# Turning the probabilities and the quantised activations by DMA in a perceiver block

### What does this kernel compute?

```python
x = x + _L0_xattn_ref(_layernorm(x), ctx_1024, Wq, Wkv, Wo, bo)   # 16 heads of 64
x = x + _L0_attn_ref(_layernorm(x), Wq, Wk, Wv, ln_gamma, ln_beta) # 16 heads of 16
x = x + _L0_ffn_ref(_layernorm(x), w1, conv_w, conv_b, w2)
...
attn = softmax(einsum('bhid,bhjd->bhij', q, k) * SCALE)     # cross attention
out = einsum('bhij,bhjd->bhid', attn, v)
...
h = bit_linear(x, w1)        # 256 -> 1024, activations and weights quantised
h = silu(depthwise_conv1d(h))
return bit_linear(h, w2)     # 1024 -> 256, h quantised per row to 8 bits
```

### Which lines change?

The probabilities no longer pass through TensorE and PSUM. GpSimd scales them in SBUF, ScalarE copies them to fp16 (`PH`), GpSimd subtracts to get the low part (`PL`), and one DMA from SBUF to SBUF turns both parts (`DT`), 128 x 1024 fp16 at a time. The quantised activations are turned by a DMA of the same shape in bf16, two per group. There are four buffers for exponents (`NE`), two for the fp16 pairs (`NP`) and four for the turned pairs (`NT`). The events stand in a new order: `PV` runs some steps behind `S`, partly in the next group, and the quantisation of the two weights, whose pieces were spread over the second iteration, stands in two places of it.

```diff
+NE, NP, NT = 4, 2, 4
 ORDER = [
...
+    ("S", 1), ("EX", 1), ("PV", -1), ("CX", 3), ("F1",), ("qp", 1, 1), ("qp", 1, 2), ("qp", 1, 3), ("q", 2),
+    ("out", 3), ("S", 2), ("S", 3), ("RB",), ("S", 4), ("PH", 0), ("PL", 0), ("F1a",), ("X0",), ("F1b",),
+    ("EX", 2), ("EX", 3), ("RC", 1), ("S", 5), ("qp", 2, 0), ("qp", 2, 1), ("EX", 4), ("y", 0), ("F2",), ("PH", 1),
+    ("PL", 1), ("EX", 5), ("DT", 0), ("RC", 2), ("y", 1), ("A1",), ("RC", 3), ("F3", 0), ("PH", 2), ("q", 3),
...
+    ("F3", 2), ("DT", 2), ("qp", 3, 1), ("DT", 3), ("PH", 4), ("PH", 5), ("PL", 4), ("PL", 5), ("S", 8), ("PV", 0),
+    ("PV", 1), ("PV", 2), ("EX", 8), ("DT", 4), ("DT", 5), ("RC", 8), ("F3b", 1), ("X1",), ("Aq",), ("Ak",),
...
+    ("RC", 15), ("F5", 1), ("AX", 1), ("PV", 10), ("XB",), ("qp", 4, 0), ("PV", 11), ("DT", 13), ("PH", 14),
+    ("AT", 1, 0), ("AT", 1, 1), ("PL", 14), ("PH", 15), ("DT", 14), ("PL", 15), ("PV", 12), ("CX", 0),
...
# SyncE
+                    elif k == "DT":
+                        sp.wait_ge(p_low, 16 * i + (e[1] + 1))
+                        sp.sem_inc(sp_passed, 1)
+                        if it.key != 0 or e[1] >= NT:
+                            sp.wait_ge(full, it.pv_full(e[1] - NT))
+                            sp.sem_inc(sp_passed, 1)
+                        sp.dma_start_transpose(pT[:, e[1] % NT].rearrange("p h t (j q) -> p (h t j) q", j=2),
+                                               prob[:, e[1] % NP].rearrange("p h t j k -> p (h t j k)")).then_inc(pT_in[e[1] % NT], 16)
...
+                    elif k == "F5":
+
+                        sp.wait_ge(n_done, 2 * i + (e[1] - 3))
+                        sp.sem_inc(sp_passed, 1)
+                        if e[1] == 0:
+                            sp.wait_ge(full, it.before(n_full, -AFTER_F6[it.key]))
+                            sp.sem_inc(sp_passed, 1)
+                        sp.dma_start_transpose(nT[:, e[1]], nb[:].rearrange("p (k t) -> p k t", k=NM)).then_inc(nT_in[e[1]], 16)
...
# GpSimd
             def scale(idx, slot):
                 pool.wait_ge(rden_done, idx + 1)
-                pool.tensor_tensor(E[:, slot], E[:, slot], rden[:, slot, :].unsqueeze(2).broadcast_to([P, 2, NK]),
-                                   ALU.mult).then_inc(scaled, 1)
+                pool.sem_inc(pool_passed, 1)
+                for j in range(2):
+                    last = pool.tensor_scalar(E[:, slot, :, j, :], E[:, slot, :, j, :], rden[:, slot, j:j + 1], 1.0, ALU.mult, ALU.mult)
+                last.then_inc(scaled, 1)
...
+                    elif k == "PL":
+                        pool.wait_ge(p_high, 16 * i + (e[1] + 1))
+                        flat = lambda t: t.rearrange("p t j k -> p (t j k)")
+                        pool.tensor_tensor(flat(prob[:, e[1] % NP, 1]), flat(E[:, e[1] % NE]), flat(prob[:, e[1] % NP, 0]),
+                                           ALU.subtract).then_inc(p_low, 1)
...
# ScalarE
-                    elif k == "T":
-                        act.activation(pT_hi[:, e[1] % 2], two(bank[:]), ACT.Copy).then_inc(hi_ready, 1)
+                    elif k == "PH":
+                        act.wait_ge(scaled, 16 * i + (e[1] + 1))
+                        if it.key > 0 or e[1] >= NP:
+                            act.wait_ge(*pT_landed(i, e[1] - NP))
+                        flat = lambda t: t.rearrange("p t j k -> p (t j k)")
+                        act.activation(flat(prob[:, e[1] % NP, 0]), flat(E[:, e[1] % NE]), ACT.Copy).then_inc(p_high, 1)
...
                         act.wait_ge(max_done, idx + 1)
+                        if it.key > 0 or (it.key == 0 and e[1] >= NE):
+                            act.wait_ge(p_low, 16 * i + (e[1] + 1 - NE))
...
-                    elif k == "F5":
-                        act.wait_ge(full, it.thru(n_full, e))
-                        act.activation(nT[:, e[1]], bank[:].bitcast(BF16).rearrange("p (k t) -> p k t", k=NM), ACT.Copy).then_inc(moved_a, 1)
# VectorE
-                    elif k == "T":
-                        low(pT_lo[:, e[1] % 2], two(bank[:]), pT_hi[:, e[1] % 2]).then_inc(moved_d, 1)
# TensorE
-                    elif k == "T":
-                        s = e[1]
-                        pe.wait_ge(scaled, 16 * i + (s + 1))
-                        for kt in range(2):
-                            for j in range(2):
-                                last = pe.transpose(bank[:, kt * 256 + j * P:kt * 256 + (j + 1) * P], E[:, s % 2, j, kt * P:(kt + 1) * P], ident[:])
                     elif k == "PV":
-                        s = (e[1] - 1) % STEPS
+                        s = e[1] % STEPS
                         b = s % GB
-                        if e[1]:
-                            whole(("T", s))
-                        else:
-
-                            pe.wait_ge(moved_d, it.thru_last(n_moved_d, ("T", s)))
+                        pe.wait_ge(*pT_landed(i, e[1]))
...
-                    elif k == "F5":
-                        t = e[1]
-                        pe.wait_ge(n_done, 2 * i + (t - 3))
-                        bb = bank[:].bitcast(BF16)
-                        for j in range(NM):
-                            last = pe.transpose(bb[:, j * P:(j + 1) * P], nb[:, j * P:(j + 1) * P], identb[:])
                     elif k == "F6":
-                        pe.wait_ge(moved_a, it.thru(n_moved_a, ("F5", 1)))
+                        for t in range(2):
+                            pe.wait_ge(nT_in[t], 16 * i - 16)
```

More of the change, by code:

```diff
@@ L38 @@
 NBANK = 8
-BANKED = ("S", "T", "PV", "qp", "q", "lnT", "out", "y", "A2", "Aq", "Ak", "Av", "AS", "AT", "APV",
-          "F2", "F3", "F4", "F5", "F6", "WS")
-PAIRED = ("T", "PV", "qp", "q", "lnT", "out", "A2", "Aq", "Ak", "Av", "AT", "F2")
+NE, NP, NT = 4, 2, 4
+BANKED = ("S", "PV", "qp", "q", "lnT", "out", "y", "A2", "Aq", "Ak", "Av", "AS", "AT", "APV",
+          "F2", "F3", "F4", "F6", "WS")
+PAIRED = ("PV", "qp", "q", "lnT", "out", "A2", "Aq", "Ak", "Av", "AT", "F2")
 ORDER = [
[25 rows of a table removed]
[22 rows of a table added]
 ]
@@ L108 @@
 WEIGHTS = {
[1 row of a table removed]
+    (0, 0): [("WQ", 3), ("LW", 0)],
     (0, 2): [("W", 0), ("LW", 1)], (0, 6): [("W", 1), ("LW", 2)], (0, 10): [("W", 2), ("LW", 3)],
[2 rows of a table removed]
+    (1, 0): [("W", 3)],
+}
+QUANTIZE = {
+    ("F4", 1, 1): [("WS", 3), ("WT", 3), ("WU", 3), ("LW", 4), ("W", 4)],
+    ("F6",): [("WS", 4), ("WT", 4), ("WU", 4)],
 }
@@ L116, with last_pv @@
             ("q", 1), ("qp", 0, 2), ("qp", 0, 3), ("WK", 1), ("WQ", 2), ("S", 0), ("C0", 1), ("EX", 0), ("RC", 0),
-            ("C0", 2), ("qp", 1, 0), ("WK", 2), ("WK", 3)]
+            ("C0", 2), ("qp", 1, 0), ("WK", 2), ("WK", 3), ("C0", 3)]
+STEP = ("S", "EX", "RC", "PH", "PL", "DT", "PV")
+def last_pv(c):
+    k = 4 * c + 3
+    return ("PV", k if ("PV", k) in ORDER else k - STEPS)
 def present(e, i):
@@ L123, in present @@
     k = e[0]
[L124 to L129, removed]
+    if k in STEP:
+        return 0 <= i + e[1] // STEPS < NG
     if k in ("qp", "q"):
@@ L148, in events @@
             out.append(e)
-            if e[0] == "T":
+            if e[0] == "DT":
                 out += WEIGHTS.get((i, e[1]), [])
+        elif i == 1:
+            out += QUANTIZE.get(e, [])
     return out
@@ L170, in freed_by_act @@
 def freed_by_act(e):
-    return e[0] in ("S", "F4", "F5")
+    return e[0] in ("S", "F4")
 def n_full(e):
@@ L188, in n_moved_a, with _after @@
 def n_moved_a(e):
-    return {"EX": 1, "F4b": 2, "F5": 1}.get(e[0], 0)
+    return {"EX": 1, "F4b": 2}.get(e[0], 0)
+def _after(l, e):
+    return sum(n_full(x) for x in l[l.index(e) + 1:])
+AFTER_F6 = {2: _after(LISTS[2], ("F6",)), NG - 1: _after(LISTS[2], ("F6",)),
+            NG: _after(LISTS[NG - 1], ("F6",)), NG + 1: _after(LISTS[NG], ("F6",))}
 class Iteration:
@@ L224, in thru, with pv_full @@
         return self.before(f, sum(f(x) for x in self.events[:n + 1]))
+    def pv_full(self, k):
+        if ("PV", k) in self.events:
+            return self.thru(n_full, ("PV", k))
+        return self.thru_last(n_full, ("PV", k + STEPS))
     def bank(self, e):
@@ L252, in bank_free @@
         f = n_moved_a if freed_by_act(own) else n_moved_d
-        return f, it.thru(f, release_event(own))
+        return [(f, it.thru(f, release_event(own)))]
     if it.key < 0:
-        return None
+        return []
     found = {}
@@ L262, in bank_free @@
             found.setdefault(f, []).append(sum(f(y) for y in l[l.index(release_event(x)) + 1:]))
[L263 to L266, removed]
+    return [(f, it.before(f, -min(after))) for f, after in found.items()]
 def program(nc, x, ctx_n, ctx_t, wq, wkT, wv, wo, bo, w2q, w2k, w2v, gamma, beta, w1T, w2T, cw, cb, dist, out):
@@ L302, in program @@
         qp_hi, qp_lo = sb("qp_hi", [P, 2, KD, GB, QH, S], F16), sb("qp_lo", [P, 2, KD, GB, QH, S], F16)
-        E = sb("E", [P, 2, 2, NK], F32)
-        nmax, den, rden = sb("nmax", [P, 2, 2], F32), sb("den", [P, 2, 2], F32), sb("rden", [P, 2, 2], F32)
```

(51 more changed lines are left out.)

### What does the profiler show before the change?

How to read it: one execution, slowest core, us unless ns; L and a number is a source line. 1 busy time by engine, 2 the same in 40 slices (tenths; PEclk the granted TensorE clock), 3 DMA queues, 4 the chain that set the end, 5 groups by cost and what they waited for, 6 DMA issues and landing times.

```text
span 1620.9 us, 45468 instructions
## 1 busy us (share of the span) xinstructions
PE 1523.8 (94%) x16068; PEld 1318.5 (81%) x16068; DVE 1374.7 (85%) x2719; ACT 1195.2 (74%) x2684; POOL 703.5 (43%) x1134
## 2 busy tenths in 40 slices
PE   3889999999999999999999999999999999999843
PEld 2768788888988888888888888898888889888632
DVE  5768989898998989899898989889898989989564
ACT  4666677878777787878777787877778787877433
POOL 3224372734436272543636263453627354353320
PEclk9999999999999999999999999999999999999876
DMA  6221010101101010110102020110101011000000
GB/s 153 73 72 60 21 54 21 60 21 34 35 15 58 21 60 21 41 40 15 47 21 60 21 60 21 34 31 17 60 21 60 21 34 46 15 28 9 14 14 7
DMA packets 59696, 61.40 MB, mean 38 GB/s; under 512 B 5648, under 2 KB 56976, under 8 KB 59536
## 3 DMA queue, kind: packets, MB, share of 16 engines
q1 hardware_dynamic: 59536, 58.92, 12.5%
HBM read 50.51 MB, written 4.19 MB: 34 GB/s over the span
## 4 chain that ended last, share of the span: by engine, by line
PE 89%; DVE 5%; ACT 4%; POOL 2%; issue 1%; SPq 0%; DMA 0%; DVEq 0%; POOLq 0%; ACTq 0%
PE bank L911 53%; PE bank L981 7%; PE bank L956 7%; PE bank L1007 5%; PE bank L1079 3%; PE bank L1051 3%; PE bank L1097 2%; PE bank L1059 2%; PE bank L1086 2%; PE bank L1069 1%; PE bank L1040 1%; PE bank L1024 1%; PE bank L1092 1%; ACT E L617 1%; PE bank L934 0%
## 5 line engine op out<-in xcount | busy, mean ns | idle before, releaser
L503 POOL TENSOR_TENSOR E<-E,rden 128x512 f32<-128x512 f32 x256 | 265.8, 1041 | 560.5 <-DVE rden L717 560.3
L911 PE MATMUL bank<-pT_hi,c_hi 128*128 128x256 f16 x1024 | 279.7, 273 | 9.9 <-ACT E L617 8.2
L911 PE MATMUL bank<-c_hi,qp_hi 128*128 128x256 f16 x1024 | 281.2, 275 | 3.4 <-DVE qp_lo L696 3.2
L911 PE MATMUL bank<-c_lo,qp_hi 128*128 128x256 f16 x1024 | 281.2, 275 | 0.0
L911 PE MATMUL bank<-c_hi,qp_lo 128*128 128x256 f16 x1024 | 281.1, 275 | 0.0
L911 PE MATMUL bank<-pT_hi,c_lo 128*128 128x256 f16 x1024 | 279.4, 273 | 0.0
L911 PE MATMUL bank<-pT_lo,c_hi 128*128 128x256 f16 x1024 | 279.3, 273 | 0.0
L593 ACT ACTIVATE o_hi<-bank 128x512 f16<-128x512 f32 x256 | 153.4, 600 | 143.2 <-PE bank L911 141.1
L617 ACT ACTIVATE E<-bank,nmax 128x256 f32<-128x256 f32 x512 | 238.7, 481 | 15.7 <-DVE nmax L712 15.4
L590 ACT ACTIVATE pT_hi<-bank 128x512 f16<-128x512 f32 x256 | 152.9, 597 | 105.4 <-PE bank L981 105.3
L696 DVE TENSOR_TENSOR o_lo<-bank,o_hi 128x512 f16<-128x512 f32 x256 | 174.7, 687 | 36.5 <-ACT o_hi L593 33.5
(11 more groups left out here) (183 smaller groups left out, 4127.5 us busy)
## 6 DMA issues: line engine op xcount, KB each, us to landing
cst<-in_ctx_n SPq DMA_DIRECT2D x64, 256.0 KB, 2.8
cst<-in_ctx_t SPq DMA_DIRECT2D x64, 256.0 KB, 3.6
xin<-in_x SPq DMA_DIRECT2D x16, 256.0 KB, 3.4
x<-in_x SPq DMA_DIRECT2D x16, 256.0 KB, 3.2
kd<-k SPq DMA_DIRECT2D x128, 32.0 KB, 2.0
out_dram<-yo SPq DMA_DIRECT2D x16, 256.0 KB, 3.0
sT<-in_wq SPq DMA_DIRECT2D x4, 256.0 KB, 8.3
o_hi<-in_wkT SPq DMA_DIRECT2D x4, 256.0 KB, 5.9
```

Source lines behind the costliest of these rows:

```text
L503: pool.tensor_tensor(E[:, slot], E[:, slot], rden[:, slot, :].unsqueeze(2).broadcast_to([P, 2, NK]), ALU.mult).then_inc(scaled, 1)
L911: last = pe.matmul(o, a, b, start=(k == 0), stop=(k == n - 1))
```

### How fast was the old version?

| what | value |
|---|---|
| time, median of 3 runs | 1618.16 us (1616.81 to 1620.47) |
| profiled execution, its time | 1622.69 us |
| its span in the profile | 1620.9 us |
| TensorE matmul busy | 1523.8 us (94%) |
| VectorE busy | 1374.7 us (85%) |
| ScalarE busy | 1195.2 us (74%) |
| GpSimd busy | 703.5 us (43%) |
| hardware DMA queue, share of 16 engines | 12.5% |

### What did the forecast say?

The prediction took TensorE, mostly its matmuls, to bound the loop: 1618 us less 130 us for the removed turns gives 1488, plus 20 us of waits gives 1508 us, with 1478 to 1565 us 8 times in 10.

### Faster or slower?

New time over old: 1.0196, so slower.

| | us |
|---|---|
| before, median of 4 runs | 1617.93 (1616.81 to 1620.47) |
| after, median of 4 runs | 1650.42 (1648.59 to 1651.08) |
| ratio, 95% interval | 1.0196 (1.018 to 1.0212) |
| predicted | 1508 (1478 to 1565) |

The changed kernel is 2% slower. First the page of the changed kernel: busy time of the engines, then the chain that ended last, by engine and by line (this answers to the earlier trace rows).

A forecast was written before the change was run, and what follows sets the result against it.

The forecast's parts named there:

- TensorE sets the pace of the loop: In two 103 us loop stretches TensorE is busy for all 103; work taken off it shortens the chain of waits.
- 130 us for the turns: Removing the turns of probabilities (7% of the chain) and quantised activations (1%) from TensorE saves 8% of 1620.9 us.
- the transposes fit: 288 new transposing DMAs of 256 KB, 4.2 us each, take 1210 us; the order should hide their latency.
- so do the other engines: Per 95 us of new loop, VectorE near 81, ScalarE near 82, GpSimd near 63: none passes TensorE.
- The strongest way to be slower: Transposes on one queue, in order, at 6.2 us each take 1786 us and set the time; slower overall given 0.15.
- 20 us for waits in the new order: TensorE, no longer full, meets some waits in the new order; an estimated 20 us added to the sum.
- The named wait: ScalarE's copy waits for an earlier transpose, as there are only two source buffers; counted within the 20 us.

### Why was the prediction wrong?

**The main cause.** The gain was there and was spent again by the order in which the events were laid out. In each lap of the loop TensorE waits 3.5 us for the spread copy of k and 2.4 us for the low part of v, both of the self-attention, which the change only re-ordered. Behind the first wait, and in some laps behind the second, it works at half its clock for a while. With these two operands replaced by constants, and every transposing DMA and every other instruction kept, the kernel took 1527.7 us instead of 1650.4: 122.7 us hang on those two waits and on what follows from them. When the waits were filled with useless matmuls, the granted clock in the loop stayed at 1.00 and the kernel took 1619.0 us; so about 31 us of the 122.7 are half clock, and the other 91 us or so, by subtraction, the waits. The waits of TensorE over the whole execution of the changed kernel come near that:

```profile
PE bank L1090 <- DMA kd<-k: 56.9, 16, 4.7
PE bank L1106 <- DVE vd_lo L751: 35.2, 15, 2.4
```

That is 92.1 us, of which 4.6 us were there in the kernel before. The same two waits explain why the kernel is slower and not just no faster. The counted laps took as long as before (92.9 us for 93.0), and the part ahead of the first output was 20.4 us longer. With the constants it was only 4.7 us longer, so 15.7 of these 20.4 us go back to the two waits as well.

**Right: TensorE sets the pace of the loop, and taking the turns off it is worth 8.2 us a lap.** In the run with constants the lap was 84.8 us, against 93.0 us before.

**Mis-sized: 130 us for the turns.** It came from the turns' 8% of the chain of waits, taken of the whole span. Only the laps of the loop are paced by TensorE: over the twelve counted laps the run with constants won 98.7 us ((93.0 - 84.77) x 12), while the part ahead of the first output was 4.7 us longer than before (309.1 us for 304.4) and the part behind the laps about the same. In all the run with constants was 93 us faster than the kernel before (1527.7 us against 1620.6 measured beside it), not 130.

**Right: the transposes fit, and so do the other engines.** A transpose lands in 3.1 us, where 4.2 us was allowed for, and TensorE waited 9.1 us for turned probabilities in the whole execution, most of it in one wait of 7.1 us near the start. For the turned quantised activations it waited 10.4 us, all behind the laps; ahead of their turns it had waited 8.0 us there before. In the run with constants, with its 84.8-us laps, VectorE, ScalarE and GpSimd were busy 783, 763 and 650 of 910 us. The strongest way to be slower that was named, transposes at 6.2 us each, did not come about.

**Wrong, and the step that failed: 20 us for waits in the new order.** The sum took out what the diff removes, named one new wait (ScalarE's copy behind an earlier transpose) and put a small round number on the rest. The 20 us came out as 122.7 us, waits and half clock together; for half clock the sum had no term. The named wait is ScalarE's and is small:

```profile
ACT prob L646 <- DMA pT<-prob: 16.7, 8, 8.1
```

None of these eight waits falls between 410 and 1320 us. The new order was read for the distance between a transpose and its use, and not for the other paths that the list also moves. Between the k projection and the scores that use it, the old list had 11.3 us of matmuls, the new one has about 6, while the copy of k took 9.6 us in the lap looked at (its eviction, then eight DMAs that take 5 us to issue and 2 us more to land). The low part of v was late in the same way: with the v projection moved earlier its wait was gone. Before, TensorE was the slowest and the rest had slack; a list made for 85-us laps needs all of its paths to fit into 85 us, and this one did not.

**The converse.** In the kernel before, with its turns still on TensorE, moving only these scores nearer to the k projection cost some 34 us (1653.0 us against 1618.7 measured beside it): the lap grew from 93.0 to 95.1 us with a 1.8-us wait for the same copy. So the nearness costs without any transposing DMA.

**What stays open.** Moving single events did not free the lap. With the scores moved later the kernel took 1669.7 us, with the v projection moved earlier as well 1652.4 us, and with the exponent and the turn behind those scores also moved 1618.3 us; each time the wait turned up at the next place of the chain: k projection, eight DMAs, scores, VectorE's products and maximum, GpSimd's subtraction, ScalarE's exponent, turn. Each engine goes through the one list in order, so a late event holds up all that stands behind it. Whether a legitimate order reaches 85-us laps was not shown; the run with constants shows only that the rates of the engines and of the transposes allow it.

### What carries over to other kernels?

When a change lays a shared order out anew, go through every path that crosses engines, not only those the change is about, and compare the work between its two ends with the time that the path takes in the trace before. Taking work off the pacing engine shortens that cover for everything else by the same amount. If TensorE must wait anyway, see what its clock does behind the wait: here useless matmuls in the gap gave back 31 us, as a test and not as an aim.

### What was not expected of the hardware?

- The granted clock fell to 0.50 behind each of eleven waits of about 3.5 us, and behind only four of the waits of 2.4 us in the same laps; in the kernel before with its scores moved up, a 1.8-us wait in each lap left it at 1.00. Adding 54 useless matmuls a lap made the changed kernel 31 us faster.
- A transposing DMA of 256 KB between two SBUF tiles lands in 3.1 us, little more than a plain load of that size (2.8 us), but fills the DMA engines more: the queue's share rose from 12.5% of 1620.9 us to 36.5% of 1649.0 us, so about 399 us for 288 of them, 1.39 us each, or 189 GB/s while busy. That is an estimate, which takes the plain DMAs to cost what they did before; these moved 58.9 MB in 202.6 us, 291 GB/s. The Trainium skill, page "Advanced Engine Details and Errata", section "X-Bar Transpose (TRN2)", says that such DMAs are as fast as regular ones and expects 350 to 400 GB/s of them; the landing time is near that of a plain load, the rate by the busy share here is below what the page expects.
- GpSimd scales 128 x 256 values by a number per partition in 509 ns, two of them as long as the one multiplication by a broadcast tile that they replaced (1041 ns).
